# x's spectra ahead of the values' projection, and group 0's spectral products in halves, in an autocorrelation and tree-feed-forward kernel

**Profile.** The page is one execution under the profiler, slowest core; times in us unless marked ns, Lnnn a source line. Parts: engine busy times, 40 slices in busy tenths (PEclk is TensorE's granted clock), DMA queues, the critical chain, the costliest instruction groups (busy, mean ns, idle before and its releaser), DMA issues.

```text
span 232.5 us, 3556 instructions
## 1 busy us (share of the span) xinstructions
PE 215.7 (93%) x1109; PEld 174.3 (75%) x1113; DVE 157.6 (68%) x406; ACT 141.9 (61%) x284; POOL 138.1 (59%) x131
## 2 busy tenths in 40 slices
PE   7779877999999979999999989999989999999983
PEld 6678775887888757778887667878857878888862
DVE  2739877797669974777599777585796536555522
ACT  3425653575644566776464697385638675888861
POOL 4291716587656457965655576087547722989850
PEclk9999999999999999999999999999999999999999
DMA  6999000019210000775300000962100029630001
GB/s 192 342 289 314 3 0 0 20 37 223 59 48 1 0 0 3 154 147 124 93 0 0 0 3 18 222 165 74 39 0 0 0 73 213 143 92 0 3 0 45
DMA packets 19171, 18.24 MB, mean 78 GB/s; under 512 B 1360, under 2 KB 18032, under 8 KB 19152
## 3 DMA queue, kind: packets, MB, share of 16 engines
q1 hardware_dynamic: 18960, 17.83, 30.6%
q10 hardware_dynamic: 192, 0.18, 0.3%
HBM read 16.56 MB, written 1.44 MB: 77 GB/s over the span
## 4 chain that ended last, share of the span: by engine, by line
PE 66%; DVE 18%; ACT 8%; issue 6%; DVEq 1%; POOL 0%; another core or an unknown queue 0%; POOLq 0%
PE hid_ps L617 7%; PE hid_ps L618 7%; PE hid_ps L616 7%; PE mlp_ps L646 7%; PE mlp_ps L652 6%; PE mlp_ps L647 6%; DVE gated L1117 4%; PE turn_ps L536 3%; ACT w_raw L853 2%; PE turn_ps L537 2%; ACT masked_hi L831 2%; PE mlp_ps L481 2%; PE hid_ps L625 2%; PE turn_ps L682 2%; PE turn_ps L508 2%
## 5 line engine op out<-in xcount | busy, mean ns | idle before, releaser
L458 POOL TENSOR_TENSOR masked_lo<-gated,masked_hi 128x512 fp32r<-128x512 f32 x76 | 97.4, 1292 | 61.2 <-ACT gated L837 60.0
L831 ACT ACTIVATE masked_hi<-gated 128x512 fp32r<-128x512 f32 x76 | 47.9, 630 | 52.5 <-DVE gated L1117 52.4
L1117 DVE SCALAR_TENSOR_TENSOR gated<-hid_ps,b_col,w_raw 128x512 f32<-128x512 f32 x76 | 56.2, 748 | 29.6 <-PE hid_ps L618 25.1
L837 ACT ACTIVATE gated<-gated 128x512 f32<-128x512 f32 x76 | 47.0, 618 | 0.0
L646 PE MATMUL mlp_ps<-masked_hi,w_hi 128*128 128x512 f32 x96 | 41.0, 427 | 0.0
L616 PE MATMUL hid_ps<-x_hi,w_hi 128*128 128x512 f32 x96 | 38.9, 405 | 0.0
L652 PE MATMUL mlp_ps<-masked_lo,w_hi 128*128 128x512 f32 x96 | 38.0, 396 | 0.0
L617 PE MATMUL hid_ps<-x_lo,w_hi 128*128 128x512 f32 x96 | 38.0, 396 | 0.0
L618 PE MATMUL hid_ps<-x_hi,w_lo 128*128 128x512 f32 x96 | 37.8, 394 | 0.0
L647 PE MATMUL mlp_ps<-masked_hi,w_lo 128*128 128x512 f32 x96 | 37.8, 394 | 0.0
L433 POOL TENSOR_TENSOR w_lo<-w_raw,w_hi 128x1024 fp32r<-128x1024 f32 x6 | 14.2, 2382 | 16.0 <-DVE sel_both L1244 6.6
(11 more groups left out here) (143 smaller groups left out, 323.9 us busy)
## 6 DMA issues: line engine op xcount, KB each, us to landing
w_raw<-leaf_rows_dram SPq DMA_DIRECT2D x38, 256.0 KB, 4.4
w_raw<-w_dram SPq DMA_DIRECT2D x6, 512.0 KB, 8.0
ctx_sb<-ctx_dram SPq DMA_DIRECT2D x4, 256.0 KB, 5.7
out_dram<-x_all SPq DMA_DIRECT2D x3, 256.0 KB, 2.3
x_all<-x_dram SPq DMA_DIRECT2D x2, 256.0 KB, 4.4
x_all<-x_dram SPq DMA_DIRECT2D x1, 512.0 KB, 9.3
sel_raw<-sel_rows_dram SPq DMA_DIRECT2D x1, 432.0 KB, 9.6
leaf_rows_dram<-sel_raw SPq DMA_DIRECT2D x4, 96.0 KB, 1.8
```

Of the source, the lines that this page charges most:

```text
L458: nc.gpsimd.tensor_tensor(masked_lo[:, s % BUFFERS], gated[n % GATED_BUFFERS][:], masked_hi[:, s % BUFFERS].bitcast(F32), ALU.subtract).th ...
L831: nc.scalar.activation(masked_hi[:, s % BUFFERS], source, ACT.Relu).then_inc(masked_hi_done, 1)
L837: nc.scalar.activation(buf, buf, ACT.Relu).then_inc(gated_relu_done, 1)
L1117: nc.vector.scalar_tensor_tensor(gated[n % GATED_BUFFERS][:], hid_ps[s % HID_BANKS][:], b1_col[:, s:s + 1], masks[load % MASK_BUFFERS][:, ...
```

**Old kernel.**

| what | us |
|---|---|
| median of 3 executions (lowest, highest) | 234.58 (234.12, 234.61) |
| the profiled execution: its own time | 234.28 |
| the profiled execution: its span | 232.5 |
| TensorE, VectorE, ScalarE, GpSimd busy | 215.7, 157.6, 141.9, 138.1 |
| chain: projection of k, group 0 (7.42 to 8.82) | 1.40 |
| chain: projection of v, group 0 (8.81 to 9.94) | 1.13 |
| chain: x's spectra, group 0 (9.94 to 10.85) | 0.91 |
| chain: projection of x, group 0 (11.52 to 12.93) | 1.41 |
| chain: first product, group 0 (13.02 to 15.15) | 3 instructions of 0.69 |
| chain: first inverse transform, group 0 (15.20 to 17.25) | 2.05 |
| chain: second product, group 0 (25.07 to 27.20) | 3 instructions of 0.69 |
| chain: second inverse transform, group 0 (27.25 to 29.32) | 2.07 |
| first product of the feed-forward layer waits for its leaf choice until | 41.68 |

**Task.**

```python
def _L0_xattn_ref(queries, keys, values, Wq, bq, Wk, bk, Wv, bv, Wo, bo):
    ...
    q_fft = jnp.fft.rfft(qT, axis=-1)
    k_fft = jnp.fft.rfft(kT, axis=-1)
    corr = jnp.fft.irfft(q_fft * jnp.conj(k_fft), n=l, axis=-1)
    top_k = int(K_FACTOR * math.log(l))
    weights, delay = jax.lax.top_k(corr, top_k)
    tmp_corr = jax.nn.softmax(weights, axis=-1)
    ...
    def step(acc, dc):
        d_i, c_i = dc
        idx = init_index[None, None, None, :] + d_i[..., None]
        pattern = jnp.take_along_axis(tmp_values, idx, axis=-1)
        return (acc + pattern * c_i[..., None], None)
    agg, _ = jax.lax.scan(step, jnp.zeros_like(vT), (delay_k, corr_k))
    ...
    return out @ Wo + bo
...
x = x + _L0_xattn_ref(_layernorm(x, axis=-1), ctx_1024, ctx_1024, ...)
x = x + _L0_ffn_ref(_layernorm(x, axis=-1), ...)
```

**Patch.** TensorE makes x's spectra of group 0 straight behind the projection of k, and the projection of v follows; ScalarE's list has the two copies in the same order. For group 0, each of the two spectral products is made in six instructions in place of three: first the three for sequences 0 and 1, then the three for sequences 2 and 3. The inverse transform of group 0 waits for the first three ahead of sequence 0, and for all six ahead of sequence 2. The counts of the semaphores grow by three for the later groups, whose products stay whole.

```diff
--- before.py
+++ after.py
@@ -494,7 +494,7 @@
             def x_spectra(i, dst):
                 if i == 2:
 
-                    pe.wait_ge(prod_done, 6)
+                    pe.wait_ge(prod_done, 9)
                 elif i > 2:
 
                     pe.wait_ge(out_done, G * (i - 2))
@@ -531,15 +531,21 @@
                     pe.wait_ge(lag_exp_done, G)
                 project(x_spec, wq, bias_rows[0], dst).then_inc(q_ps, 1)
 
-            def inverse(dst, odd):
-                for b in range(G):
+            def inverse(dst, odd, halves=None):
+
+                for b in range(G):
+                    if halves and b % 2 == 0:
+                        pe.wait_ge(halves, 3 * (b // 2 + 1))
                     nc.tensor.matmul(by_seq(dst)[:, b], prod[:, b], cos, start=True, stop=False)
                     last = nc.tensor.matmul(by_seq(dst)[:, b], prod_swap[:, b], odd, start=False, stop=True)
                 return last
 
             def correlate(i):
-                pe.wait_ge(prod_done, 3 * i + 3)
                 pe.wait_ge(table_in, 16)
+                if i == 0:
+                    inverse(corr_bank(0), neg_sin, prod_done).then_inc(corr_ps, 1)
+                    return
+                pe.wait_ge(prod_done, 3 * i + 6)
                 inverse(corr_bank(i), neg_sin).then_inc(corr_ps, 1)
 
             def turn_lag_weights(j):
@@ -562,7 +568,10 @@
                 nc.tensor.matmul(turn[2][:], dft, flat(lag_wT), start=True, stop=True).then_inc(w_spec_ps, 1)
 
             def aggregate(j):
-                pe.wait_ge(prod2_done, 3 * j + 3)
+                if j == 0:
+                    inverse(turn[0], sin, prod2_done).then_inc(agg_ps, 1)
+                    return
+                pe.wait_ge(prod2_done, 3 * j + 6)
                 inverse(turn[0], sin).then_inc(agg_ps, 1)
 
             def project_out(j):
@@ -747,8 +756,8 @@
             idle_products(11, mlp_ps[1])
             ctx_spectra(0, hid_ps[2])
             project_k(0, turn[2])
+            x_spectra(0, turn[1])
             project_v(0, turn[0])
-            x_spectra(0, turn[1])
             project_x(0, q_bank(0))
             ctx_spectra(1, hid_ps[0])
             correlate(0)
@@ -919,8 +928,8 @@
             copy(bias_sel[:], table[:, C_BIASSEL:C_BIASSEL + P]).then_inc(table_cast, 1)
             take_ctx_spectra(0, hid_ps[2])
             take_k(0, turn[2])
+            take_x_spectra(0, turn[1])
             take_v(0, turn[0])
-            take_x_spectra(0, turn[1])
             take_ctx_spectra(1, hid_ps[0])
             split_weights(w1_raw, w1_hi, w1_in, w1_hi_done, 0)
             act.wait_ge(table_in, 16)
@@ -1013,15 +1022,21 @@
                 step.wait(dve, known)
                 normalise(1, x_of(j), x2_norm, x2_norm_done)
 
-            def product(spec, src, part, done):
-                a, b = spec, by_seq(src)
+            def product(spec, src, part, done, batches=slice(0, G)):
+                a, b = spec[:, batches], by_seq(src)[:, batches]
                 up, down = slice(0, HALF), slice(HALF, P)
                 if part == 0:
-                    nc.vector.tensor_tensor(prod[:], a, b, ALU.mult).then_inc(done, 1)
+                    nc.vector.tensor_tensor(prod[:, batches], a, b, ALU.mult).then_inc(done, 1)
                 elif part == 1:
-                    nc.vector.tensor_tensor(prod_swap[up], a[up], b[down], ALU.mult).then_inc(done, 1)
+                    nc.vector.tensor_tensor(prod_swap[up, batches], a[up], b[down], ALU.mult).then_inc(done, 1)
                 else:
-                    nc.vector.tensor_tensor(prod_swap[down], a[down], b[up], ALU.mult).then_inc(done, 1)
+                    nc.vector.tensor_tensor(prod_swap[down, batches], a[down], b[up], ALU.mult).then_inc(done, 1)
+
+            def product_in_halves(spec, src, done):
+
+                for first in (0, 2):
+                    for part in range(3):
+                        product(spec, src, part, done, slice(first, first + 2))
 
             def corr_product(j, parts=range(3)):
                 dve.wait_ge(k_done, j + 1)
@@ -1029,6 +1044,9 @@
                 if j > 0:
 
                     dve.wait_ge(agg_ps, j)
+                if j == 0:
+                    product_in_halves(k_spec[:, 0], q_bank(0), prod_done)
+                    return
                 for part in parts:
                     product(k_spec[:, j], q_bank(j), part, prod_done)
 
@@ -1070,6 +1088,9 @@
             def agg_product(j, parts=range(3)):
                 dve.wait_ge(v_done, j + 1)
                 dve.wait_ge(w_spec_ps, j + 1)
+                if j == 0:
+                    product_in_halves(v_spec[:, 0], turn[2], prod2_done)
+                    return
                 for part in parts:
                     product(v_spec[:, j], turn[2], part, prod2_done)
```

**Effect.** New time over old: 0.9943, so faster.

The changed kernel takes 233.21 us (median of 6 executions, 232.97 to 233.72) against 234.59 us before (234.12 to 234.61). The ratio is 0.9943, with a 95% interval of 0.9927 to 0.996: faster by 1.4 us, or 0.6%. The profiled execution took 233.16 us, and its span is 231.3 us (before: 234.28 and 232.5).

A forecast was written before the change was run, and what follows sets the result against it. The prediction took a chain of single-step waits through TensorE, ScalarE and VectorE, up to group 0's leaf choice, as the bound. Gains of 0.78, 0.4 and 0.3 us, in all about 1.45, gave 233.1 us, between 232.5 and 233.9.

The forecast's parts named there:

- main mechanism: Up to group 0's leaf choice no engine is full; cutting the chain of single-step waits should move everything behind it.
- three terms: Gains on group 0's chain: x's spectra ahead of v's projection 0.78, first product's halves 0.4, second product's halves 0.3 us.
- the order: Group 0 start: v's projection covers ScalarE's 0.60 us copy; x's projection ends at 12.15 in place of 12.93, gain 0.78.
- the halves of the first product: Group 0: six halves at 0.43 take 2.6 us, the inverse's second half 1.16 behind them; gain 0.4.
- halves of the second product: Group 0: inverse ends 0.5 us sooner, but x's later statistics end last by about 0.2 before agg; gain 0.3.
- way to no change: A later wait of the loop, on GpSimd or a load, takes the gain back; chance 0.10 within 0.2%.
- The way to slower: Halves cost 0.65 us, each product 1.8 more; sum +1.1, time 235.7 us; chance of slower 0.04.

**Why the prediction was right.**

The forecast was 233.1 us (232.5 to 233.9), and the kernel took 233.21: right in its total and in its main mechanism. Each of its three terms was off in size, by 0.05 to 0.15 us, and a pause in VectorE behind the first product, which cost 0.1 us by the rows, was not foreseen. That the total came within 0.1 us is in part luck: the order gave 0.13 us more than forecast, and the halves of the first product 0.15 less. The main cause of the gain is that the change shortens three places of one chain of single steps, and that the whole loop starts from this chain. With the order alone the kernel took 233.57 us against 234.62; with the halves alone it took 234.13 against 234.62. Counted from the spectra of ctx to the second step of the feed-forward layer, which leaves out the varying length of the idle products at the start, the order alone saves 0.91 us, the halves alone 0.57, and both together 1.51. The parts add up.

| part | forecast, us | by the rows, us |
|---|---|---|
| order | 0.78 | 0.91 |
| halves of the first product, on top of the order | 0.4 | 0.25 |
| halves of the second product, on top of both | 0.3 | 0.35 |
| sum | 1.48 (stated as about 1.45) | 1.51 |

**The order.** The forecast had the projection of v cover ScalarE's copy of 0.60 us, with x's spectra held up a little by x's norm. Both were so. The gain is the idle 0.69 us of TensorE that is gone, and 0.27 by which the projection of x is shorter where no wait stands ahead of it (0.89 in place of 1.16), less what the norm holds up. With the order alone, in a run that started like the profile of before, the projection of x ended at 12.09 (forecast 12.15, before 12.93). The size was 0.13 too small, mainly because the forecast let x's spectra, held up by the norm, take 1.08 us (8.81 to 9.89), and with the order alone they took 0.97. How long they are held up depends on when TensorE starts, since VectorE's norm does not move with it (it ends between 9.16 and 9.34 us in the seven profiles of this kernel and its variants). The spectra took 1.10 us in a profile whose spectra of ctx started at 5.69, 0.97 with a start at 5.88, and 0.89 in the profile of the changed kernel, with a start at 6.21. So the gain from the order varies by about 0.2 us with the start, and counting from the spectra of ctx does not take this out: of the 0.35 us of the second product's halves, 0.06 is such a hold-up.

**The halves of the first product.** The forecast took a half at 0.43 us, six at 2.6. They start 0.45 apart, the instruction itself 0.42, and six take 2.68. The first inverse then ends 3.89 us after the product's start (12.43 to 16.32) in place of 4.23 (13.02 to 17.25): 0.34, where the forecast's own figures give 0.44 (stated as 0.4). A further 0.1 was lost behind it, which the forecast did not have. VectorE pauses in the ninth-lag step, as the changed kernel's timeline shows:

```profile
19.54 0.28 DVE L1073 MATCH_REPLACE8 corr_less<-ninth,corr_less 128x128 f32<-128x128 f32 x1
...
20.02 0.28 DVE L1073 MATCH_REPLACE8 corr_less<-ninth,corr_less 128x128 f32<-128x128 f32 x1
```

against the timeline with the order alone:

```profile
19.64 0.27 DVE L1055 MATCH_REPLACE8 corr_less<-ninth,corr_less 128x128 f32<-128x128 f32 x1
...
19.90 0.28 DVE L1055 MATCH_REPLACE8 corr_less<-ninth,corr_less 128x128 f32<-128x128 f32 x1
```

The two instructions start 0.48 us apart in place of 0.26. The pause is at this place in all five kernels whose first product is in halves, and in neither of the two where it is whole. Behind it, the lag weights are ready later: TensorE's first weight load of their turn waits 0.3 us for them, and the turn takes 0.56 us in the chain in place of 0.45. The idle products that TensorE runs ahead of the turn hide the rest: the inverse was 0.93 ahead of before, the copy of the turned lag weights behind it 0.83 (22.36 against 23.19).

**The halves of the second product.** The forecast had the inverse 0.5 sooner, then the statistics of a later group ending last by about 0.2, for a gain of 0.3. The chain of the changed kernel does go through the statistics, and agg starts 3.99 us after the product's start in place of 4.27, a gain of 0.28. The two numbers on the way were both too large. TensorE had to wait for the second half after all: VectorE's six instructions took 2.68 us where the forecast had 2.6, and the second half started at 26.98, 0.05 behind them. So the inverse ended 0.36 sooner and not 0.5 (3.89 us after the product's start in place of 4.25). The statistics then cost 0.09 (agg at 28.23, inverse done at 28.14) and not 0.2. That moving the statistics away would give this 0.09 back was not tried.

**Nothing takes it back.** The forecast's way to no change was a later wait of the loop. The pieces of the chain that stood at 65 and 228 us before are 1.14 and 1.15 us earlier, as is the first matmul that waits for group 0's leaf choice (40.54 against 41.68).

**The way to slower.** It needed halves at 0.65 us; they take 0.42. With the inverse transforms waiting for all six instructions, so that the halves are paid for and nothing overlaps, the kernel took 236.42 us, and 235.03 with idle products that kept TensorE's clock up; neither is faster than before, so it is the overlap, not the splitting, that brings the halves' share.

**The price of a half.** By this trace, 512 elements take 0.69 us and 256 take 0.42, so the 256 elements that are left away save 0.27, and an estimate of 0.15 is left as the fixed part. The Trainium skill ("VectorE: DVE Perf Modes", the section on the trn2 errata) says that an instruction pays a fixed cost whatever its size; the page speaks of sources in SBUF, and one of the two here lies in PSUM. The trace agrees, by these two lengths.

**What to carry to other kernels.**

Where a chain of single steps feeds a full loop, look for work of one engine that stands ahead of the chain but is not needed by it, and move it behind, into a wait: here it covered a copy of 0.60 us and gave 0.9 us. Cutting a producer in two pays when the consumer's first half fits into the producer's second half; count the fixed cost of each added instruction (here 0.18 us for each whole instruction that became two), and look at what stands next in the producer's list, which may now end last. Compare profiles from a common event behind the start, not from zero, when the start itself varies by up to 0.6 us, and look for pieces that wait for an engine whose work does not move with that event (here x's norm).

**What the runs showed of the hardware that was not expected.**

- With the inverse transforms waiting for all six instructions, TensorE was idle for 2.04 us ahead of group 0's first inverse. The granted clock fell from 2.4 to 1.2 GHz (it reads 0.50 from 15 to 18 us), and the inverse took 3.65 us in place of 2.05; with 1.39 us of idle time, in the kernel before, it stayed at 1.00. With the gap filled by idle products it stayed at 1.00 too, and the kernel went from 236.42 to 235.03 us. Here the overlap was worth more than the time that it hides: without it the kernel took 3.2 us longer, of which filling the gap gave 1.4 back.
- With three more VectorE instructions ahead of it, VectorE's ninth-lag step had a pause of 0.2 us, at the same instruction in all five kernels that had them. What makes it is not shown by any run.
